# Row gathers of a graph layer, with and without a bound on their indices

## The chip, the cores and the metric

One core of a Trainium2 chip runs the whole program. The metric is the device time of one execution in microseconds (us), the median of several runs. The profile and the trace come from one further execution, taken by the hardware profiler.

## The reference, cut to what matters

There are 12,500 nodes with 64 features, and 212,500 edges sorted by their destination (`dst`), each with 64 features of its own. Every index in `src` and `dst` lies between 0 and 12,499.

```python
h = jnp.maximum(_layernorm(x, axis=-1), 0.0)
msg_in = jnp.concatenate([h[src], edge_attr_64], axis=1)
msg = relu(msg_in @ W_pre + b_pre)
z_sum = segment_sum(msg, dst, num_segments=num)
deg = segment_sum(ones, dst, num_segments=num)
z = z_sum / maximum(deg, 1.0)[:, None]
out = x + where(deg[:, None] > 0, relu(z @ W_up + b_up) + h, h)
```

## The kernel before

The edges are worked through in 415 chunks of 512 (`CHUNK`), and 20 edges are left for a tail. A step is 5 chunks (`U`), so there are 83 steps. For each chunk a tile `comb[u]` of 128 partitions x 4 x 128 is filled: SP loads the edge features into its right half (line 281), and POOL (GpSimd) fetches the left half, `h[src]`, with 4 indirect DMAs of 128 rows each (line 386). One row is 64 floats, 256 bytes. The index of each row comes from a column of an int32 tile in SBUF.

- In the first three steps (60 gathers) the rows come from `x` in HBM, and DVE and ACT normalize them in place. Meanwhile DVE and ACT work out `h` for all nodes, and SP stores it as `h_table`.
- From step 3 on (1,600 gathers) the rows come from `h_table`. A hardware loop on POOL runs over the steps.
- After the loop POOL gathers the 20 rows of the tail (line 406), and reads a flag. If an edge lies outside its window, a slow general path follows (its gather is at line 420); with these inputs it is not taken.

What happens to a chunk then: PE turns `comb[u]` (line 576), ACT copies it out of PSUM (`comb_t`, line 492), PE multiplies by `W_pre` (line 582), DVE adds the bias with a maximum (`msg`, line 815), PE multiplies by a one-hot matrix and so sums up the messages of 64 neighbouring nodes (line 592), and DVE adds this window to the accumulator `acc` (lines 829 and 831). PE goes by a fixed order: turn of chunk n, multiplication of n-1, sum of n-2. Once in each step PE, DVE and SP also finish 150 nodes.

What orders POOL: before the 4 gathers of a chunk it waits for `src_idx_set` (ACT has copied the chunk's 512 indices into `src_idx[u]`, line 488, which ACT does after the turn of the chunk 5 before) and for `turned` (PE has turned the chunk that last lay in `comb[u]`). There are 5 tiles `comb`, so POOL can be up to five chunks ahead. Within a chunk the 4 gathers follow each other with nothing between them but the write of one register.

An engine has a sequencer, which reads instructions ahead and writes registers, and the part that executes. [...]

Of the kernel before, what the change touches and what calls it, by code (L numbers as in the profile page):

```python
# [29 lines left out]
def gnn_kernel(nc, x, src, dst, edge, W_pre, b_pre, W_up, b_up, out):  # L30
# [3 lines left out]
    N, D = x.shape  # L34
# [64 lines left out]
    with ExitStack() as ctx:  # L99
# [3 lines left out]
        def sem(name):  # L103
            return ctx.enter_context(nc.semaphore(name))
# [121 lines left out]
        h_in = [sem(f"h_in{u}") for u in range(U)]  # L226
# [4 lines left out]
        tail_h_in = sem("tail_h_in")  # L231

        g_in, g_h_in, g_turned, g_evac, g_mult = sem("g_in"), sem("g_h_in"), sem("g_turned"), sem("g_evac"), sem("g_mult")
# [131 lines left out]
        @block.gpsimd  # L365
        def _(pool):
            steps = [0]

            def step(ins):
                steps[0] += 1  # L370
                ins.then_inc(pool_prep, 1)
                pool.wait_ge(pool_prep, steps[0])

            step(pool.memset(ident[:, :], 0.0))
            pool.affine_select(out=ident[:, :], in_=ident[:, :], compare_op=ALU.not_equal, fill=1.0,
                               base=0, pattern=[[-1, P]], channel_multiplier=1).then_inc(consts_made, 1)
            pool.iota(iota[:, 0:WIN], pattern=[[1, WIN]], base=0, channel_multiplier=0,
                      allow_small_or_imprecise_dtypes=True).then_inc(consts_made, 1)

            pool.iota(base_min[:, :], pattern=[[FIN, STEPS]], base=-(LAG - 1) * FIN, channel_multiplier=0  # L380
                      ).then_inc(consts_made, 1)

            def gather(u, table, index):
                pool.sem_inc(gathers_begun, 1)
                for j in range(J):
                    pool.indirect_dma_start(  # L386
                        out=comb[u][:, j, 0:D], out_offset=None, in_=table[:, :],
                        in_offset=bass.IndirectOffsetOnAxis(ap=index[:, j:j + 1], axis=0),
                        bounds_check=N - 1).then_inc(h_in[u], 16)

            pool.wait_ge(first_src_in, 16)
            for u in range(U):
                gather(u, x, first_src[:, u, :])
            pool.wait_ge(src_cols_done, 4 + 1)
            for i in range(1, RAW):
                for u in range(U):
                    pool.wait_ge(turned, i * U + (u - U + 1))
                    gather(u, x, src_cols[:, i, u, :])
            pool.wait_ge(h_stored, 16 * PIECES)
            with pool.Fori(RAW, STEPS) as i:  # L400
                for u in range(U):
                    pool.wait_ge(src_idx_set, i * U + (u - RAW * U + 1))
                    pool.wait_ge(turned, i * U + (u - U + 1))
                    gather(u, h_table, src_idx[u])
            pool.wait_ge(tail_in, 16 * 4)
            pool.indirect_dma_start(
                out=tail_comb[:, 0:D], out_offset=None, in_=h_table[:, :],
                in_offset=bass.IndirectOffsetOnAxis(ap=tail_src[:, 0:1], axis=0),
                bounds_check=N - 1).then_inc(tail_h_in, 16)

            pool.wait_ge(flag_ready, 1)
            flag = pool.value_load(n_outside[0:1, 0:1], min_val=0, max_val=FLAG_MAX)
            with pool.If(flag > 0):
                pool.wait_ge(onehot_ready, CHUNKS)
                pool.iota(iota[:, :], pattern=[[1, GN]], base=0, channel_multiplier=0,
                          allow_small_or_imprecise_dtypes=True).then_inc(iota_wide, 1)
                with pool.Fori(0, GT) as t:
                    pool.wait_ge(g_in, 48 * t + 48)
                    pool.sem_inc(gathers_begun, 1)
                    pool.indirect_dma_start(  # L420
                        out=comb[0][0:GE, 0, 0:D], out_offset=None, in_=h_table[:, :],
                        in_offset=bass.IndirectOffsetOnAxis(ap=g_src[:, 0:1], axis=0),
                        bounds_check=N - 1).then_inc(g_h_in, 16)
            with pool.Else():
                pool.nop()

# [571 lines left out]
```

## Time and profile before

| | |
|---|---|
| median of 3 runs | 2278.15 us (2277.98 to 2280.39) |
| span of the profiled execution | 2684.0 us |
| POOL busy | 1689.9 us, 63% of the span |
| PE busy | 1492.6 us, 56% |
| DVE busy | 966.0 us, 36% |
| ACT busy | 366.5 us, 14% |
| mean granted TensorE clock | 0.705 |

The profile page has a span of 2684.0 us for the profiled execution, 405.9 us more than the median of the runs that were only timed; it gives no other time of that execution. So busy shares and waits have to be read with care: a duration of one record can be used, but the sum of all waits belongs to the profiled execution only.

A row of the timeline has start, duration, engine, line, operation, the tiles written and read, and in brackets how long the engine sat idle before it and what released it. "issue" is a wait for nothing that the profile shows, "remote" one for a releaser that it doesn't know. POOLq is the sequencer of POOL.

### The profile page before, as it was taken

The numbers are of one execution on the slowest core, as the hardware profiler recorded it, in microseconds if no ns is written. First come the engines' busy times: TensorE is split into PE (matmuls) and PEld (weight loads), VectorE is DVE, ScalarE is ACT, GpSimd is POOL, SyncE is SP. The second block draws the span as 40 slices with busy tenths as digits, with TensorE's granted clock in tenths as the row PEclk, the third lists the DMA queues.
The fourth block names the chain that finished last, engine by engine and source line by source line (L and its number), as shares of the span: only waits on it lengthen the run. The fifth ranks groups of instructions, "written<-read, shape, count | busy, mean of one in ns | idle before, by whom it ended". The sixth has DMA issues, their size and how long they took to land.

```text
span 2684.0 us, 36139 instructions
## 1 busy us (share of the span) xinstructions
PE 1492.6 (56%) x9009; PEld 1412.8 (53%) x9009; DVE 966.0 (36%) x2800; ACT 366.5 (14%) x1011; POOL 1689.9 (63%) x1669
## 2 busy tenths in 40 slices
PE   0455565655555655555646555555555655655656
PEld 0455554555554655555645555555555545645545
DVE  2543333333333333333333333333333333333334
ACT  3331111111111111111111111111111111111111
POOL 3466666666666666666656666666666666666663
PEclk9776676676677677767666677776776676677667
DMA  1322121212122211112212121122221111221111
GB/s 57 103 53 45 44 53 44 46 44 45 44 49 47 48 44 44 44 44 47 49 40 49 44 44 44 44 47 46 48 46 44 44 44 45 50 50 44 44 45 40
DMA packets 316544, 127.02 MB, mean 47 GB/s; under 512 B 288537, under 2 KB 288803, under 8 KB 316363
## 3 DMA queue, kind: packets, MB, share of 16 engines
q1 hardware_dynamic: 263376, 72.35, 11.5%
q0 software_dynamic: 53152, 54.51, 9.2%
q8 instruction: 5, 0.08, 0.0%
q14 instruction: 11, 0.08, 0.0%
HBM read 120.31 MB, written 6.40 MB: 47 GB/s over the span
## 4 chain that ended last, share of the span: by engine, by line
another core or an unknown queue 30%; PE 29%; issue 19%; DVE 9%; DVEq 4%; DMA 4%; SPq 4%; ACT 1%; ACTq 0%
PE bank L582 12%; PE bank L592 10%; PE bank L576 6%; DVEq L820 3%; DVE deg_win L826 3%; DMA comb<-in_edge_attr_dram 2%; DMA acc<-in_dst_dram 2%; DVE acc L829 1%; SPq L273 1%; SPq L281 1%; DVE msg L815 1%; ACT comb_t L492 1%; DVE x_area L844 1%; PE bank L600 1%
## 5 line engine op out<-in xcount | busy, mean ns | idle before, releaser
L386 POOL DMA_INDIRECT comb<-h_table,src_idx x1600 | 1626.5, 1017 | 878.2 <-issue 481.7
L592 PE MATMUL bank<-onehot,msg 128*128 128x64 f32 x3320 | 621.5, 352 | 696.0 <-DVE acc L829 440.7
L592 PEld LDWEIGHTS bank<-onehot,msg 128*128 128x128 f32 x3320 | 597.3, 270 | 732.2 <-issue 644.9
L582 PE MATMUL bank<-w_pre,comb_t 128*128 128x128 f32 x3320 | 624.0, 348 | 168.4 <-ACT comb_t L492 100.4
L815 DVE TENSOR_TENSOR msg<-bank,b_neg 128x512 f32<-128x512 f32 x415 | 286.2, 690 | 1132.8 <-remote 601.9
L582 PEld LDWEIGHTS bank<-w_pre,comb_t 128*128 128x128 f32 x3320 | 572.6, 259 | 196.9 <-ACT comb_t L492 118.4
L576 PE MATMUL bank<-ident,comb 128*128 128x128 f32 x1660 | 348.2, 348 | 256.1 <-DMA comb<-in_edge_attr_dram 225.6
L576 PEld LDWEIGHTS bank<-ident,comb 128*128 128x128 f32 x1660 | 265.2, 197 | 270.1 <-DMA comb<-in_edge_attr_dram 201.9
L488 ACT ACTIVATE src_idx<-src_cols 128x4 int32 x400 | 81.8, 205 | 2184.7 <-remote 1347.3
L826 DVE TENSOR_REDUCE deg_win<-onehot 128x64 f32<-128x256 f32 x415 | 245.4, 591 | 51.3 <-issue 23.0
L829 DVE TENSOR_TENSOR acc<-acc,bank 128x64 f32 x415 | 90.6, 218 | 424.5 <-remote 375.8
L492 ACT ACTIVATE comb_t<-bank 128x512 f32<-128x512 f32 x415 | 240.2, 579 | 11.3 <-remote 10.3
L808 DVE TENSOR_TENSOR onehot<-iota,rel_cols 128x256 f32<-128x256 f32 x415 | 174.8, 421 | 14.1 <-issue 8.5
L831 DVE TENSOR_TENSOR acc<-acc,deg_win 128x64 f32 x415 | 94.6, 228 | 2.7
L386 POOL DMA_INDIRECT comb<-in_x_dram,src_cols x40 | 41.0, 1024 | 77.4 <-PE bank L576 63.6
L600 PE MATMUL bank<-w_up,x_area 128*75 128x65 f32 (+1 forms) x328 | 56.3, 265 | 1.5 <-ACT x_area L498 1.5
L601 PE MATMUL bank<-b_last,x_area 128*75 128x65 f32 (+1 forms) x328 | 55.8, 263 | 0.0
L600 PEld LDWEIGHTS bank<-w_up,x_area 128*75 128x75 f32 (+1 forms) x328 | 44.2, 182 | 1.6 <-issue 1.6
L601 PEld LDWEIGHTS bank<-b_last,x_area 128*75 128x75 f32 (+1 forms) x328 | 43.8, 180 | 0.0
L498 ACT ACTIVATE x_area<-acc 128x300 f32 (+1 forms) x82 | 36.9, 452 | 15.3 <-DVE acc L831 7.0
L565 PE MATMUL bank<-ident,acc 83*128 83x83 f32 x40 | 6.1, 348 | 47.1 <-ACT acc L465 47.1
L565 PEld LDWEIGHTS bank<-ident,acc 83*128 83x128 f32 x40 | 5.6, 227 | 47.3 <-issue 47.1
(92 smaller groups left out, 245.8 us busy)
## 6 DMA issues: line engine op xcount, KB each, us to landing
comb<-in_edge_attr_dram SPq DMA_DIRECT2D x415, 128.0 KB
comb<-h_table,src_idx POOLq DMA_INDIRECT x1600
x_area<-in_x_dram SPq DMA_DIRECT2D x4, 781.2 KB
h_table<-h_nodes SPq DMA_DIRECT2D x4, 781.2 KB
x_area<-in_x_dram SPq DMA_DIRECT2D x80, 37.5 KB
x_area<-h_table SPq DMA_DIRECT2D x80, 37.5 KB
out_dram<-x_area SPq DMA_DIRECT2D x80, 37.5 KB
acc<-in_src_dram SPq DMA_DIRECT2D x1, 830.0 KB
```

The costliest lines, as they stand in the source:

```text
L386: pool.indirect_dma_start(out=comb[u][:, j, 0:D], out_offset=None, in_=table[:, :], in_offset=bass.IndirectOffsetOnAxis(ap=index[:, j:j + ...
L492: act.activation(comb_t[SLOT[u]][:, :, :], ps_t[SLOT[u]][:, :].rearrange("p (j e) -> p j e", j=J), ACT.Copy).then_inc(evacuated, 1)
L576: last = pe.transpose(ps_t[SLOT[u]][:, j * P:(j + 1) * P], comb[u][:, j, :], ident[:, :])
L582: last = pe.matmul(ps_m[SLOT[u]][:, j * F:(j + 1) * F], comb_t[SLOT[u]][:, j, :], w_pre[:, :], start=True, stop=True)
L592: last = pe.matmul(ps_w[:, 0:WIN], msg[SLOT[u]][:, j, :], onehot[u][:, j, :], start=(j == 0), stop=(j == J - 1))
L600: pe.matmul(o, sums[:, 0, q, 0:p], w_up[:, :], start=True, stop=False)
L601: last = pe.matmul(o, sums[:, 1, q, 0:p], b_last[:, :], start=False, stop=True)
L808: dve.tensor_tensor(onehot[u][:, :, :], iota[:, 0:WIN].unsqueeze(1).broadcast_to([P, J, WIN]), rel.unsqueeze(2).broadcast_to([P, J, WIN]), ...
L815: dve.tensor_tensor(msg[SLOT[u]][:, :, :], ps_m[SLOT[u]][:, :].rearrange("p (j f) -> p j f", j=J), b_neg[:, :].unsqueeze(1).broadcast_to([ ...
L826: dve.tensor_reduce(deg_win[:, :], onehot[u][:, :, :].rearrange("p j w -> p w j"), AX.X, ALU.add).then_inc(deg_summed, 1)
L829: dve.tensor_tensor(z, z, ps_w[:, 0:WIN], ALU.add).then_inc(added, 1)
L831: dve.tensor_tensor(deg, deg, deg_win[:, :], ALU.add).then_inc(deg_added, 1)
```

## The change

At the three places where the kernel gathers rows, the argument `bounds_check` (the largest index allowed, N - 1 = 12,499) is replaced by None. The order of instructions on every engine stays the same. [...] Each gather has the same rows, bytes, destination and semaphore as before.

```diff
@@ gather(u, table, index): four for each chunk
                         in_offset=bass.IndirectOffsetOnAxis(ap=index[:, j:j + 1], axis=0),
-                        bounds_check=N - 1).then_inc(h_in[u], 16)
+                        bounds_check=None).then_inc(h_in[u], 16)
@@ the tail's 20 rows
                 in_offset=bass.IndirectOffsetOnAxis(ap=tail_src[:, 0:1], axis=0),
-                bounds_check=N - 1).then_inc(tail_h_in, 16)
+                bounds_check=None).then_inc(tail_h_in, 16)
@@ the general path, which isn't taken
                         in_offset=bass.IndirectOffsetOnAxis(ap=g_src[:, 0:1], axis=0),
-                        bounds_check=N - 1).then_inc(g_h_in, 16)
+                        bounds_check=None).then_inc(g_h_in, 16)
```

## Rows read from the trace of the kernel before

**Rows 1.** Page, span and part 1: busy us, share of the span, instructions.
```profile
span 2684.0 us, 36139 instructions
...
PE 1492.6 (56%) x9009; PEld 1412.8 (53%) x9009; DVE 966.0 (36%) x2800; ACT 366.5 (14%) x1011; POOL 1689.9 (63%) x1669
```

**Rows 2.** Timeline of POOL, 1200 to 1232: two waits, and eight gathers in a row.
```profile
1207.66 1.01 POOL L386 DMA_INDIRECT comb<-h_table,src_idx  x1 [0.30 <-issue]
1210.98 1.01 POOL L386 DMA_INDIRECT comb<-h_table,src_idx  x1 [2.31 <-ACT src_idx L488]
1212.29 1.01 POOL L386 DMA_INDIRECT comb<-h_table,src_idx  x1 [0.30 <-issue]
...
1220.18 1.01 POOL L386 DMA_INDIRECT comb<-h_table,src_idx  x1 [0.30 <-issue]
1223.89 1.01 POOL L386 DMA_INDIRECT comb<-h_table,src_idx  x1 [2.70 <-ACT src_idx L488]
```

**Rows 3.** Groups of POOL by shape: count, busy us, mean ns, idle before and releasers.
```profile
L386 POOL DMA_INDIRECT comb<-h_table,src_idx x1600 | 1626.5, 1017 | 878.2 <-issue 481.7 <-ACT src_idx L488 379.2 <-PE bank L576 10.9
L386 POOL DMA_INDIRECT comb<-in_x_dram,src_cols x40 | 41.0, 1024 | 77.4 <-PE bank L576 63.6 <-issue 11.6 <-remote 2.2
L386 POOL DMA_INDIRECT comb<-in_x_dram,first_src x20 | 20.5, 1023 | 7.8 <-issue 7.8
L406 POOL DMA_INDIRECT tail_comb<-h_table,tail_src x1 | 1.0, 962 | 0.3 <-issue 0.3
```

**Rows 4.** Timeline around 1200: a turn on PE, and ACT's copies behind it.
```profile
1200.22 0.61 PE L576 MATMUL bank<-ident,comb 128*128 128x128 f32 x4
...
1202.61 0.21 ACT L488 ACTIVATE src_idx<-src_cols 128x4 int32 x1 [7.32 <-remote]
1202.72 0.58 ACT L492 ACTIVATE comb_t<-bank 128x512 f32<-128x512 f32 x1
```

**Rows 5.** Timeline of POOL, head: last gathers from x, first from h_table.
```profile
87.47 1.01 POOL L386 DMA_INDIRECT comb<-in_x_dram,src_cols  x1 [57.40 <-PE bank L576]
...
147.40 1.01 POOL L386 DMA_INDIRECT comb<-in_x_dram,src_cols  x1 [0.30 <-issue]
150.88 1.01 POOL L386 DMA_INDIRECT comb<-h_table,src_idx  x1 [2.48 <-remote]
```

**Rows 6.** Timeline, 2650 to the end: the last gather of the loop, the tail's.
```profile
2652.17 1.01 POOL L386 DMA_INDIRECT comb<-h_table,src_idx  x1 [0.30 <-issue]
...
2653.48 0.96 POOL L406 DMA_INDIRECT tail_comb<-h_table,tail_src  x1 [0.30 <-issue]
```

**Rows 7.** Same timeline, after the last gather: PE works off the chunks that wait.
```profile
2662.04 0.61 PE L576 MATMUL bank<-ident,comb 128*128 128x128 f32 x4
...
2662.48 1.06 PE L582 MATMUL bank<-w_pre,comb_t 128*128 128x128 f32 x8
...
2663.38 1.00 PE L592 MATMUL bank<-onehot,msg 128*128 128x64 f32 x8
...
2664.22 0.60 PE L576 MATMUL bank<-ident,comb 128*128 128x128 f32 x4
...
2666.93 0.61 PE L576 MATMUL bank<-ident,comb 128*128 128x128 f32 x4
```

**Rows 8.** Line 386: durations in ns (min/median/max), first and last start in us.
```profile
L386 POOLq MOVE  x1660: 29/29/29, 2.9 to 2649.1; - x185
L386 POOL DMA_INDIRECT comb<-h_table,src_idx x1600: 1004/1010/1258, 150.9 to 2652.2; - x178
L386 POOL DMA_INDIRECT comb<-in_x_dram,src_cols x40: 1004/1010/1272, 87.5 to 147.4; - x40
```

## The prediction

> **What bounds the kernel now.** I began with the page's busy shares, which look as if nothing bounded this kernel: POOL 63%, PE 56%, DVE 36% [rows 1]. But the span, 2684.0 us, is 405.9 us over the median of the timed runs, 2278.15 us, so the first question is what the timed runs do without. I read the timeline of POOL next. Where POOL does not wait, a gather's record is 1.01 us long and the next one starts 0.30 us after its end. Seven gathers from 1212.29 to 1220.18 are six intervals in 7.89 us, or 1.315 us each [rows 2]. At other places POOL sits idle 2.31 or 2.70 us, released by ACT's copy of the indices [rows 2]. Over the whole loop the 1,600 gathers have 1626.5 us busy and 878.2 us idle before them [rows 3]. The usual 0.305 us each are 488 us of that idle time, so 390 us were real waits. The span less these waits is 2294 us, within 0.7% of the median of the timed runs.
>
> The waits come from late signals. A turn on PE ends at 1200.83, but ACT's copy that waits for it starts only at 1202.61, and the profile names no releaser that it knows [rows 4]. Such pauses are most of what ACT and then POOL wait for, and PE does not work in them. I take them to belong to the profiled execution. A second sum bears this out: the first gather from `h_table` starts at 150.88 [rows 5]; 1,600 gathers at 1.315 us are 2104.0 us; and from the start of the tail's gather at 2653.48 to the end of the span there are 30.5 us [rows 6]. Together 150.9 + 2104.0 + 30.5 = 2285.4 us, 0.3% over the median (the end is drawn out by the same pauses). So in a timed run POOL makes one gather after another with no wait worth naming from 150 us on, and everything else hides behind it.
>
> How far behind is the next engine? After the last gather PE has several chunks ready and works them off without pauses: turns start at 2662.04, 2664.22 and 2666.93, 2.2 us apart, or 2.7 us with the step's projection between them [rows 7]. POOL needs 4 x 1.315 = 5.26 us for a chunk. POOL could get almost twice as fast before PE at this clock takes over, so whatever a gather loses or gains shows in full, 1,600 times. One ns per gather is 1.6 us, or 0.07%. What a measurement of this kernel can tell from no change is about 0.2%, 4.6 us, and that is 2.8 ns per gather.
>
> **The change part by part.** It moves nothing. It removes two things.
>
> First, the register write in front of each gather: 1,660 at 29 ns [rows 8], 48 us if they were on the path. [...] The last register write at line 386 starts at 2649.1 and the last gather of the loop at 2652.17 [rows 6, 8]: the sequencer is about three gathers ahead, and the idle time between two records is 0.30 us before the first gather of a chunk just as between the others [rows 2]. The gather in progress hides the write; I count 0. Its cover is gone only where POOL has waited, since the sequencer then starts from the wait: in a timed run that is the start of a step's gathers in the head, some six places, together under 1 us.
>
> Second, the test of the indices itself, inside the 1.315 us of a gather. No row shows a gather without a bound, so I bound it. The nearest row for what depends on the number of rows is the tail's gather: 20 rows took 962 ns where 128 take 1010 (median) [rows 3, 8]. So 108 further rows, with their index, test, address and descriptors, cost 48 ns, 0.44 ns each, and the test of a row can be only a part of that. One end is therefore 0: 1,600 x 0 = 0. The other end is all of the 48 ns: 76.8 us. The test may also have a part that is paid once per gather (fetching the bound, deciding whether any row was out of it), which this difference does not show and which would sit in the 962 ns that both have; this can push the gain over 48 ns. I take the middle, 24 ns, because a test is one of several things done to a row, and a fixed part adds to it: 1,600 x 24 ns = 38.4 us. No row is nearer to one end than to the other. Of the 60 gathers of the head I count none: the first 20 are followed by a wait of 57.40 us, and the 40 after them by one of 2.48 us for the table to be stored [rows 5], which 40 x 24 ns = 1.0 us only lengthens.
>
> [...]
>
> The sum: 2278.15 - 0 - 38.4 = 2239.8, so 2240 us in a timed run. In terms of the profiled execution, the gathers of the loop become 38 us shorter as well, but its waits for late signals take most of this up, so I expect its span to fall by less (2684 to between 2650 and 2684), and it says little.
>
> **The rivals.**
>
> *The test costs nothing that shows.* [...] For it speaks that 962 of the 1010 ns do not depend on the number of rows [rows 3, 8], so most of a gather is something other than looking at indices. Against it speaks that only 2.8 ns are needed to leave this case. It gives 2278 us, at best 2277 with the places at which POOL waited. [...]
>
> *The fixed part is large.* [...] Then more than 48 ns go; with twice that, 96 ns, it is 153.6 us and 2125 us. Nothing in the trace speaks for it but that it isn't excluded by the equal 962 ns.
>
> *Slower: without a bound the gather takes another way that is longer.* The place is the same 1.01 us, and it decides from +2.8 ns on. Records of line 386 scatter from 1004 to 1258 ns with a median of 1010 [rows 8]. A step of 20 ns would be 32 us, 2310 us; the longest record as the rule, +248 ns, would be 397 us. Against it: less is asked of the engine, and neither the rows nor the bytes change. A collision of faster gathers with the edge loads is no such rival, since the rate of the data changes by under 2%.
>
> *The register write is on the path after all* in timed runs: 1,600 x 29 ns = 46 us, 2232 us, from the first part alone. The last write's lead of 3 us [rows 6, 8] speaks against it. It falls into the forecast's range and sign.
>
> **How the numbers follow.** Forecast (a gain between 2.8 and 57 ns per gather, from whichever part): 0.46, and with it 2187 to 2273.5 us. Large fixed part: 0.07, below that. No change that shows: 0.38, 2273.5 to 2282.7. Slower: 0.09. The range that leaves out no more than 2 in 10 runs from 2190 to 2283: it leaves out the large fixed part, the slower case, and the edge of the forecast's own range. The forecast's own range is 2187 to 2273. Faster by over 0.2%: 0.46 + 0.07 = 0.53; within it 0.38; slower 0.09.
>
> **What would show it.** In the profile after, the median record of line 386 and the distance of two gathers without a wait decide everything: about 0.986 and 1.291 us for the forecast, 1.010 and 1.315 for no change, above them for slower. The register writes at line 386 must be gone. The tail's gather says which part the test had: if its 962 ns fall as much as the 1010, the cost was fixed; if they stay, it was per row. The gaps of 0.30 us should stay; if they shrink instead of the record, the test lay behind the record's end. The prediction is wrong at its base if the time falls by less or more than 1,600 times the change of that distance, because then POOL was not what the timed runs wait for.

## The result and the profile after

The changed kernel takes 2179.89 us (2177.73 to 2182.54, 4 runs) where the kernel before takes 2279.22 us: a ratio of 0.9566, 95% interval 0.9554 to 0.9577, 99.3 us less. 2240 us were forecast with a range down to 2190, so the sign was right, and the size was two and a half times what I had worked out.

The page of after, its span and part 1, to be held against [rows 1]:

```profile
span 2175.9 us, 34478 instructions
...
PE 1434.8 (66%) x9009; PEld 1381.3 (63%) x9009; DVE 974.8 (45%) x2800; ACT 368.7 (17%) x1011; POOL 1584.9 (73%) x1669
```

This profiled execution has a span 4.0 us under the median, so the pauses that drew out the profiled execution of before are not here. POOL's groups by shape in after, which answer to [rows 3] (count, busy us, mean ns, idle before and its releasers):

```profile
L386 POOL DMA_INDIRECT comb<-h_table,src_idx x1600 | 1524.7, 953 | 487.9 <-issue 487.6 <-PE bank L576 0.3
...
L406 POOL DMA_INDIRECT tail_comb<-h_table,tail_src x1 | 0.9, 902 | 0.3 <-issue 0.3
```

In the loop POOL waits 0.3 us in all for another engine; everything else of its idle time is the 0.305 us behind each gather. Line 386 in after, which answers to [rows 8]: durations in ns (min/median/max), first and last start. There is no MOVE any more: the page of after has 1,661 instructions fewer than that of before, which are the 1,660 MOVE records of [rows 8] and one at the tail's line 406.

```profile
L386 POOL DMA_INDIRECT comb<-h_table,src_idx x1600: 941/947/1190, 145.1 to 2156.4; - x178
```

And POOL's timeline where [rows 2] were read, five intervals in 6.25 us, 1.25 us each (947 ns and the gap make 1.252):

```profile
1214.40 0.95 POOL L386 DMA_INDIRECT comb<-h_table,src_idx  x1 [0.30 <-issue]
1215.65 0.94 POOL L386 DMA_INDIRECT comb<-h_table,src_idx  x1 [0.31 <-issue]
...
1220.65 0.95 POOL L386 DMA_INDIRECT comb<-h_table,src_idx  x1 [0.31 <-issue]
```

So the record went from 1010 to 947 ns, the gap stayed, and 1,600 x 63 ns = 100.8 us is the measured 99.3 us to within 1.5 us. The page's chain of work that ended last, in shares of the span, now says so itself (POOL's gathers 66%, the gaps between them most of the 24% of issue):

```profile
POOL 66%; issue 24%; DMA 3%; SPq 2%; POOLq 2%; DVE 2%; PE 1%; ACT 0%; DVEq 0%; ACTq 0%
```

What had to be found out: which part of the change the 63 ns come from, whether they are paid per row or per gather, why the 48 ns that I took for the rows' whole share were too few, and how much nearer the next limit has come.

### The profile page after: what moved, and what is told of

Same layout as the page of the kernel before. It is cut to its first block, busy times and chain, and to the rows that moved or that the text cites. A ratio compares the mean times of both kernels' runs of the same rounds, so it can differ in the third digit from the quotient of the medians.

```text
span 2175.9 us, 34478 instructions
## 1 busy us (share of the span) xinstructions
PE 1434.8 (66%) x9009; PEld 1381.3 (63%) x9009; DVE 974.8 (45%) x2800; ACT 368.7 (17%) x1011; POOL 1584.9 (73%) x1669
## 4 chain that ended last, share of the span: by engine, by line
POOL 66%; issue 24%; DMA 3%; SPq 2%; POOLq 2%; DVE 2%; PE 1%; ACT 0%; DVEq 0%; ACTq 0%
POOL comb L386 66%; DMA comb<-in_edge_attr_dram 2%; SPq L273 1%; DMA comb<-in_x_dram,src_cols 1%; SPq L271 0%; POOLq L402 0%; POOLq L400 0%; PE bank L582 0%; POOLq L384 0%; POOLq L403 0%; PE bank L576 0%; DVE e_stats L712 0%; DMA comb<-h_table,src_idx 0%; ACT acc L437 0%; PE bank L592 0%
## 5 line engine op out<-in xcount | busy, mean ns | idle before, releaser
L386 POOL DMA_INDIRECT comb<-h_table,src_idx x1600 | 1524.7, 953 | 487.9 <-issue 487.6
L576 PE MATMUL bank<-ident,comb 128*128 128x128 f32 x1660 | 340.8, 341 | 674.0 <-DMA comb<-h_table,src_idx 616.6
L576 PEld LDWEIGHTS bank<-ident,comb 128*128 128x128 f32 x1660 | 224.0, 171 | 723.7 <-issue 558.7
L582 PE MATMUL bank<-w_pre,comb_t 128*128 128x128 f32 x3320 | 631.5, 354 | 3.6 <-ACT comb_t L492 3.4
L582 PEld LDWEIGHTS bank<-w_pre,comb_t 128*128 128x128 f32 x3320 | 588.4, 266 | 6.0 <-ACT comb_t L492 5.3
L592 PEld LDWEIGHTS bank<-onehot,msg 128*128 128x128 f32 x3320 | 563.1, 255 | 1.7 <-DVE msg L815 1.6
L592 PE MATMUL bank<-onehot,msg 128*128 128x64 f32 x3320 | 557.0, 327 | 1.3 <-DVE acc L829 1.3
```

The costliest lines, as they stand in the source:

```text
L386: pool.indirect_dma_start(out=comb[u][:, j, 0:D], out_offset=None, in_=table[:, :], in_offset=bass.IndirectOffsetOnAxis(ap=index[:, j:j + ...
L576: last = pe.transpose(ps_t[SLOT[u]][:, j * P:(j + 1) * P], comb[u][:, j, :], ident[:, :])
L582: last = pe.matmul(ps_m[SLOT[u]][:, j * F:(j + 1) * F], comb_t[SLOT[u]][:, j, :], w_pre[:, :], start=True, stop=True)
L592: last = pe.matmul(ps_w[:, 0:WIN], msg[SLOT[u]][:, j, :], onehot[u][:, j, :], start=(j == 0), stop=(j == J - 1))
```

## The experiments

My theory after the result: the test lies inside the gather's record, and is paid once per gather. I took the record for the making of the gather's descriptors, which no trace shows; what they show is that the data move later: behind the 96 waits of more than 2.5 us in before, a gather's first packet of 2,048 bytes starts 0.70 to 0.86 us after the end of its record. The rivals: the register write on POOL's sequencer costs part or all of it, or the test is paid per row. All the edits below are made to the kernel after, so the tail's single gather has no bound in any of them; a gather's group is named by its median record. The kernel before, timed again beside each group of runs, had medians of 2272.3 to 2275.9 us, up to 7 us under the 2279.2 of the first comparison, and the unbounded gathers of 128 rows in these runs have median records of 942 to 944 ns where nothing is mixed, not 947.

### The test without the register writes

```diff
+            bound = pool.alloc_register("bound")
+            pool.reg_mov(bound, N - 1)
...
-                        bounds_check=None).then_inc(h_in[u], 16)
+                        bounds_check=bound).then_inc(h_in[u], 16)
```

> The kernel after, but each gather of a chunk (line 386) has the bound of 12,499 again, taken from a register that POOL writes once before the first gather. So the test is back and the 1,660 register writes stay away. If the test inside the making of the descriptors costs the 62 ns per gather, the median record is 1.010 us again and the time 2279 us. If the register write (29 ns on POOL's sequencer) costs 29 ns of the 62 by being on the path, the record falls to about 0.98 us and the time is 2279 - 46 = 2233 us. If the write is the whole of it, 2180 us.

Measured: 2274.51 us, ratio to before 1.0006 (0.9996 to 1.0016). The trace has 34,479 instructions, one more than that of after and 1,660 fewer than that of before. Removing 1,660 register writes while the bound stays changes nothing that shows. POOL's groups by shape in this kernel:

```profile
L389 POOL DMA_INDIRECT comb<-h_table,src_idx x1600 | 1617.4, 1011 | 487.6 <-issue 486.4 <-ACT src_idx L491 0.6 <-PE bank L579 0.6
```

This row does a second service. The kernel does the work of before, gather by gather, and its profiled execution has a span of 2269.8 us with 1.2 us of waits for other engines, where that of before had 390 [rows 3]. The pauses were that one execution's.

### The register writes without the test

```diff
                 for j in range(J):
+                    pool.reg_mov(bound, N - 1)
                     pool.indirect_dma_start(
```

> The kernel after (no bound), with the register write of 12,499 put back in front of each gather, though no gather reads it. If only the test costs, the record is 0.947 us and the time 2180 us. If the write is on the path, 29 ns x 1,600 more: 2226 us. If the write is the whole difference: 2279 us.

Measured: 2173.38 us, 0.9558 (0.9542 to 0.9574), as the kernel after, with a median record of 944 ns. But this run did not test what it was made for. The first lines of the pages, of after and then of this kernel:

```profile
span 2175.9 us, 34478 instructions
```
```profile
span 2172.9 us, 34478 instructions
```

The number of instructions is the same, and the trace has no MOVE at the line of the write, where before had 1,660. Writes that no gather reads did not reach the program that ran, so what was timed is the kernel after once more. It serves as that in what follows, since it ran on the same chip as `reg_once`.

The first run is enough by itself. `reg_once` differs from before by the register writes and by the tail's one gather, and without them it is 1.8 us slower, which is within the noise. It differs from after only by the bound in the gathers (and its one write), and that is 2274.51 - 2173.38 = 101.1 us. So all of the gain that can be seen is in the gather's own handling of a bound. Whether a register write would cost something between gathers without a bound, no run shows.

### How many rows a gather has

Only the first 64, 16 or 20 rows are fetched in the gathers of the loop, with and without the bound; the rest of the gathered rows is missing. Shown is the edit for 64 rows without it; the others have another number, or `bounds_check=N - 1`.

```diff
-                        out=comb[u][:, j, 0:D], out_offset=None, in_=table[:, :],
-                        in_offset=bass.IndirectOffsetOnAxis(ap=index[:, j:j + 1], axis=0),
+                        out=comb[u][0:rows, j, 0:D], out_offset=None, in_=table[:, :],
+                        in_offset=bass.IndirectOffsetOnAxis(ap=index[0:rows, j:j + 1], axis=0),
...
-                    gather(u, h_table, src_idx[u])
+                    gather(u, h_table, src_idx[u], 64)
```

> The kernel before, but each of the 1,600 gathers of the loop fetches only the first 64 of its 128 rows (the other half of comb keeps what the first three steps left there, so half of the gathered data is missing). If a gather costs 0.44 ns for each row, as the tail's gather let me estimate, the record is 1010 - 28 = 982 ns and the time 2279 - 45 = 2234 us. If rows cost nothing, 1010 ns and 2279 us. If they cost more than the tail's gather showed, it is below that.

> The same with 64 rows and no bound. If the test is paid once for each gather, the record is again 63 ns under the bounded one (919 against 982 ns) and the time 99 us under it. If it is paid per row, the difference halves: 31 ns and 50 us.

> With the bound, and 16 of the 128 rows in each gather of the loop (seven eighths of the gathered data are missing), one row for each of the 16 DMA engines. By 0.44 ns per row the record is 1010 - 49 = 961 ns and the time 2279 - 79 = 2200 us.

> 16 rows and no bound. Paid once per gather: 63 ns less than with the bound (898 ns), 99 us. Paid per row: an eighth, 8 ns and 12 us. [...]

> With the bound, and 20 of the 128 rows in each of the 1,600 gathers of the loop (the rest of the gathered data is missing), the size of the tail's gather. If the tail's single record of 962 ns was typical for 20 rows, the median is 962 ns, and then 16 rows with 893 ns and 20 rows with 962 ns stand on two sides of a step. If it was not, the 20 rows lie on the line of the runs with 16, 64 and 128 rows (893, 952 and 1010 ns), at about 898 ns, and the row cost of 0.44 ns in my sum came from a record that a first or last gather draws out.

> The same without a bound: 55 ns less than with it, as with 16 rows, if the price of the bound is per gather; the tail's records gave 60 ns between the kernels before and after, but from 895 to 966 ns between kernels whose tail gather is the same.

The rows of the line of the gathers (min/median/max ns), in the order just named:

```profile
L386 POOL DMA_INDIRECT comb<-h_table,src_idx x1600: 945/952/1210, 147.0 to 2162.6; - x178
```
```profile
L386 POOL DMA_INDIRECT comb<-h_table,src_idx x1600: 893/899/1152, 145.9 to 2087.1; - x178
```
```profile
L386 POOL DMA_INDIRECT comb<-h_table,src_idx x1600: 888/893/1143, 146.6 to 2072.7; - x178
```
```profile
L386 POOL DMA_INDIRECT comb<-h_table,src_idx x1600: 832/838/1097, 145.2 to 1993.7; - x178
```
```profile
L386 POOL DMA_INDIRECT comb<-h_table,src_idx x1600: 948/962/1365, 147.9 to 2174.0; - x178
```
```profile
L386 POOL DMA_INDIRECT comb<-h_table,src_idx x1600: 875/892/1203, 146.0 to 2068.6; - x178
```

The last column is the difference of the two times divided by 1,600. With 64 and 16 rows the times are of two runs each, with 20 rows of one, and the 128 rows are `reg_once` and `write_only`.

| rows | with bound, ns (us) | without, ns (us) | price of the bound by median records, ns | by times, ns |
|---|---|---|---|---|
| 16 | 893 (2093.4) | 838 (2015.7) | 55 | 49 |
| 20 | 962 (2196.0) | 892 (2089.7) | 70 | 66 |
| 64 | 952 (2184.2) | 899 (2110.3) | 53 | 46 |
| 128 | 1010 (2274.5) | 944 (2173.4) | 66 | 63 |

The two prices differ because up to 8% of the records are over 60 ns longer than the median, and those without a bound more often (8% of them with 16 rows, against 4% with a bound): with 16 rows the means are 900 and 851 ns, 49 apart, where the medians are 55 apart. What the kernel gains goes by the means and the times.

Most of the price is paid once per gather. With 16 rows it is 78 us of time, where a price per gather asked for 99 us and one per row for 12. The theory of a price per row alone falls. But the price is not quite the same for all sizes either: it is some 15 ns higher with 128 rows than with 16 or 64 (11 to 13 ns by the medians), and the 74 us with 64 rows lie in the middle between the two expectations, 99 and 50. It does not grow in a line, being no higher with 64 rows than with 16, and what the last 15 ns are, no run shows.

The table also shows what a row costs. From 16 to 128 rows it is (944 - 838) / 112 = 0.95 ns without a bound, and (1010 - 893) / 112 = 1.04 ns with one. I had worked with 0.44, so my expectations of 982 and 961 ns for 64 and 16 rows with the bound were 30 and 68 ns too high. The 20 rows of the tail do not lie on this line: they take 962 ns where the line gives 897. They are no shorter gather of the same kind. Each gather of 20 rows leaves ten packets of two rows (512 bytes) in the trace, and gathers of 16, 64 and 128 rows leave sixteen packets with data. Why they are ten, and why such a gather takes longer, no run shows. My second expectation for the 20 rows (on the line, at 898 ns) was wrong; the first, a step, was right. The tail's record as such is also a poor witness: the same gather of 20 rows without a bound, once in each kernel, took from 882 to 966 ns.

### Error or skip

```diff
-                        bounds_check=None).then_inc(h_in[u], 16)
+                        bounds_check=N - 1, oob_is_err=False).then_inc(h_in[u], 16)
```

> The kernel before, but a row out of bounds would be skipped where before it is an error (no index here is out of bounds). If the cost is the comparison of the indices, the record stays 1.010 us and the time 2279 us. If it is the error handling, the record falls towards 0.947 us and the time towards 2180 us. [...]

Measured: 2251.73 us, 0.9906 (0.9889 to 0.9922), median record 997 ns. So 13 ns of the price belong to the mode in which a row out of bounds is an error. Neither 1010 nor 947 ns came: the record fell, but by a fifth of the way. The other 50 ns come with the bound in either mode, and what the engine does in them no run shows.

The same mode without a bound:

> The kernel after (no bound), with the mode in which a row out of bounds would be skipped instead of being an error. With a bound this mode's record was 997 ns against 1010. If the 13 ns are the error handling of a gather that has a bound, they are gone without one: 944 to 947 ns, 2174 to 2180 us. If they belong to the error mode whether or not there is a bound, the record falls to about 932 ns and the time by 1,600 x 13 ns = 21 us to 2155 us.

Measured: 2174.53 us, 0.9564 (0.9548 to 0.9579), median record 944 ns. The unbounded gathers of `write_only` have 944 ns too; so the error mode costs nothing where there is no bound to test.

### Bounded and unbounded gathers mixed

```diff
-                        bounds_check=None).then_inc(h_in[u], 16)
+                        bounds_check=N - 1 if j % 2 else None).then_inc(h_in[u], 16)
```

> Of the four gathers of a chunk, the second and the fourth keep the bound, the first and the third have none. If each gather pays for its own test and POOL's gathers are the path, the records fall into two groups (1.010 and 0.947 us) in turn, and the time is the middle: (2279 + 2180) / 2 = 2230 us. If the two ways cost something to switch between (code or state fetched anew), both groups are longer and the time is above 2230, up to 2279 or beyond. If the pace is set by something that the four gathers of a chunk share, one bounded gather in a chunk costs as much as four, and the time is 2279 us.

Measured: 2234.41 us, 0.9824 (0.9808 to 0.984). The gathers of the two kinds take turns with two durations, as POOL's timeline in this kernel shows:

```profile
1199.29 0.95 POOL L386 DMA_INDIRECT comb<-h_table,src_idx  x1 [0.30 <-issue]
1200.54 1.03 POOL L386 DMA_INDIRECT comb<-h_table,src_idx  x1 [0.31 <-issue]
1201.87 0.94 POOL L386 DMA_INDIRECT comb<-h_table,src_idx  x1 [0.30 <-issue]
1203.12 1.03 POOL L386 DMA_INDIRECT comb<-h_table,src_idx  x1 [0.30 <-issue]
```

But the bounded ones take 1028 ns, not 1010, and the time is about 10 us over the middle of the two pure kernels beside it, (2274.51 + 2173.38) / 2 = 2223.9. I formed a side theory of a price per change of kind and halved the changes:

```diff
+                        bounds_check=N - 1 if j >= 2 else None).then_inc(h_in[u], 16)
```

> Of the four gathers of a chunk the first two have no bound and the last two have it: as many bounded ones as in the run with every second one, but half as many changes from one kind to the other. There the bounded gathers took 1028 ns where a row of bounded ones takes 1010. If the 18 ns are paid at each change to a bounded gather, the third now has 1028 ns and the fourth 1010, and the time is 400 x 18 ns = 7 us under that of the run with every second one, 2227 us. If they have to do with the place or with mixing as such, both have 1028 ns and the time stays at 2234 us.

Measured: 2249.93 us, 0.9896 (0.988 to 0.9913), slower than with twice as many changes. The timeline:

```profile
1204.74 0.96 POOL L386 DMA_INDIRECT comb<-h_table,src_idx  x1 [0.31 <-issue]
1206.01 1.03 POOL L386 DMA_INDIRECT comb<-h_table,src_idx  x1 [0.30 <-issue]
1207.35 1.02 POOL L386 DMA_INDIRECT comb<-h_table,src_idx  x1 [0.30 <-issue]
1208.67 0.96 POOL L386 DMA_INDIRECT comb<-h_table,src_idx  x1 [0.30 <-issue]
```

Both bounded gathers take 1025 ns, and the unbounded ones 965 instead of 944 to 947. The price per change is refuted, and "both 1028" is only half of it, since here the unbounded ones pay too. Why a mixture costs more stays open; what is shown is that the two tried here cost 10 and 26 us more than the mean of their parts.

### How near the next limit is

One gather for each chunk of the loop in place of four; three quarters of the gathered rows are missing, and PE's wait is counted to match.

```diff
-                for j in range(J):
+                for j in range(count):
...
-                    gather(u, h_table, src_idx[u])
+                    gather(u, h_table, src_idx[u], 1)
```

> The kernel after with one gather for each chunk of the loop in place of four (three quarters of the gathered data are missing; all else is done). POOL then needs 1.25 us for a chunk. The burst behind the last gather of before showed PE at 2.2 to 2.7 us a chunk, so PE and the chain through ACT and DVE take over: 400 chunks x 2.5 to 3.5 us + 145 + 20 us, 1170 to 1570 us. If it stays above 2000 us, something other than POOL was close behind the gathers all along.

Measured: 1505.09 us, one run, inside the expected 1170 to 1570. The 400 gathers of the loop start from 144.7 to 1471.7 us, 3.32 us a chunk, and POOL now waits for ACT:

```profile
L386 POOL DMA_INDIRECT comb<-h_table,src_idx x400 | 376.9, 942 | 951.3 <-ACT src_idx L488 927.2 <-issue 20.4 <-PE bank L579 3.7
```

The rest of the kernel needs 3.3 us for a chunk, more than the 2.2 to 2.7 us of the burst [rows 7], which had its edges loaded already (here PE waits 297 us for edges). POOL needs 4 x 1.252 = 5.0 us in the kernel after, so I estimate that a gather could still lose a third before anything else shows. The estimate is rough: this run moves a quarter of the gathered bytes, and its granted TensorE clock was 0.887, where after had 0.781.

### A version that beats both

If POOL is the path from the first gather of the table on, everything that delays that gather is paid in full. SP's queue in after, from its timeline (start, us):

```profile
1.77 0.25 SPq L268 DMA_DIRECT2D acc<-in_src_dram  x1
2.06 10.13 SPq L271 DMA_DIRECT2D base_row<-in_dst_dram  x1
12.24 29.09 SPq L273 DMA_DIRECT2D base_row<-in_dst_dram  x1
...
44.20 39.94 SPq L281 DMA_DIRECT2D comb<-in_edge_attr_dram  x5
```

SP is held for 29 us at the load of a single number (line 273) behind the load of `src` (line 268), and again for 40 us at the first edges behind the load of `dst` (line 278). POOL's timeline meanwhile:

```profile
86.85 0.95 POOL L386 DMA_INDIRECT comb<-in_x_dram,src_cols  x1 [58.14 <-PE bank L576]
```

The loads of `src` and `dst` have 83 partitions of 10,240 bytes. The trace has their 83 packets one behind the other, 0.41 us apart, from 9.8 to 43.8 us for `src`; a packet takes 0.39 us (median), and the next one starts at most 0.08 us after its end. That such a load goes over one DMA engine was my guess. I cut each load in two, and doubled the counts that ACT and DVE wait for:

```diff
-            sp.dma_start(src_f.bitcast(i32), src_steps).then_inc(src_in, 16)
+            for a, b in ((0, 80), (80, STEPS)):
+                sp.dma_start(src_f[a:b].bitcast(i32), src_steps[a:b]).then_inc(src_in, 16)
...
-            sp.dma_start(dst_f.bitcast(i32), dst_steps).then_inc(dst_in, 16)
+            for a, b in ((0, 80), (80, STEPS)):
+                sp.dma_start(dst_f[a:b].bitcast(i32), dst_steps[a:b]).then_inc(dst_in, 16)
```

> The kernel after, with the loads of src and dst (83 partitions of 10 KB each) cut into 80 and 3 partitions, and nothing else changed. In the trace of after, POOL stands idle for 58 us of the head, until PE's first turn, which waits for the edges; SP is held up for 10 and 29 us at the loads of base_row behind the load of src, which takes 42 us for 830 KB. If that load goes over one DMA engine because 83 is a prime, and blocks the others' queues, it takes a few us now, SP is free, the first turn is 30 to 45 us earlier and the time 2135 to 2150 us. If the head is bound by the work of DVE and ACT on the node table or by DMA volume, it gains under 10 us.

Measured: 2126.09 us (2124.11 to 2127.83), 0.9341 of before (0.9325 to 0.9357), some 50 us under the kernel after, where I had expected 2135 to 2150. SP's queue and POOL in this kernel:

```profile
1.76 0.67 SPq L269 DMA_DIRECT2D acc<-in_src_dram  x2
...
3.41 8.00 SPq L274 DMA_DIRECT2D base_row<-in_dst_dram  x1
...
15.59 12.79 SPq L283 DMA_DIRECT2D comb<-in_edge_attr_dram  x5
```
```profile
36.32 0.97 POOL L388 DMA_INDIRECT comb<-in_x_dram,src_cols  x1 [7.57 <-PE bank L578]
...
93.27 0.94 POOL L388 DMA_INDIRECT comb<-h_table,src_idx  x1 [0.30 <-issue]
```

POOL's long wait fell from 58.1 to 7.6 us, and the loop starts at 93.3 us where it started at 145.1: 51.8 us earlier, which is the whole gain. It was over my 30 to 45. The packets of `src` now overlap, and the last one starts at 13.9 us where it started at 43.5. Only 83 and 80 + 3 partitions were run; that it lies in 83 being a prime, no run shows.

## Why the prediction was right or wrong

- **What bounds the kernel: right.** A page on which no engine was busy more than 63% belonged to a kernel whose timed runs wait for POOL from the first gather of `h_table` on. The gain is the change of the distance between gathers times 1,600, as the prediction's last test asked.
- **The distance to the next limit: too large.** I had PE at 2.2 to 2.7 us a chunk and POOL "almost twice as fast"; the rest of the kernel took 3.3 us, so the factor is nearer 5.26 / 3.32 = 1.6. The forecast did not hang on it.
- **The register writes at 0: right,** by `reg_once`, which drops them and keeps the bound. (The lead of the last write is 3.07 us, 2.3 gathers and not three.)
- **The size of the test's term, 24 ns per gather: wrong.** It measures 63 ns. This is the step that failed, and it failed in two places. I took the rows' share of a gather from the tail's record, a single one and of another kind (20 rows, ten packets); with the bound, 112 further rows cost 117 ns and not the 48 that 108 rows seemed to cost. And I let the test sit in the rows' share, with the part paid once per gather as an addition, where it is the other way round: 49 of the 63 ns are there with 16 rows. The rule "half of the rows' share", with the share put right, would have given 58 ns, close to the 63, and that would have been luck, since most of the price does not depend on the rows. A gather has over 800 ns that no row explains, and the question to ask was what the bound does to those.
- **The rival that comes nearest is the large fixed part,** to which I gave 0.07. Its place, a part paid once per gather, is the one found, at the low end of its size (63 ns of "over 48"). In which way a gather pays it, no run shows. The reason against it, that nothing in the trace spoke for it, was no reason: nothing could, since every gather in that trace had a bound.
- **The test for the parts, the tail's gather, was no test.** It fell from 962 to 902 ns and so pointed to a fixed price, which is true, but equal tail gathers scatter by more than that.
- **What spoke for no change,** that 962 of the 1010 ns did not depend on the number of rows, did not make the test free. 64 rows take 61 ns more than 16 (899 against 838 ns), so a further row does cost something, about 1 ns, and 49 of the 63 ns of the bound lie in what 16 rows cost already.
- **The other rivals:** no change and slower did not come; the nearest neighbour on that side is the mixture of both kinds, whose gathers cost up to 21 ns more than those of their own kind (965 against 944 ns).
- **The profiled span** fell from 2684 to 2175.9 us where I expected 2650 or more. I had taken the pauses for a property of profiling; they were of one execution.

## What to carry to other kernels

Hold the profiled span against the timed runs first; if they differ, multiply the undisturbed interval of each engine's repeated work by its count, and see which product is the timed one. A cost inside one instruction can have a part per instruction and a part per row (of the bound's 63 ns, 49 are there with 16 rows), and the second must be taken from many records at two sizes of the same kind, never from a tail's single one, and by means or times where a few records are much longer than the rest; where only the bounded form is in the trace, the range must reach as far as the fixed part allows. With indices that are known to be good, gather without a bound: here it is worth 63 of 1315 ns. And when an experiment adds something that nothing reads, count its records in the trace before its time is believed.

## What the runs showed of the hardware that I had not expected

- An indirect DMA of 256-byte rows without a bound costs POOL 838 ns for 16 rows and 944 to 947 for 128, plus 0.30 us until the next one starts: under 1 ns a row on about 1.13 us. Its bound costs 53 to 70 ns more by the median records (46 to 66 by the times), of which 13 are the error mode (1010 against 997 ns, with 128 rows).
- A gather of 20 rows (892 ns) takes 54 ns more than one of 16, nearly as much as one of 64 (899).
- Bounded and unbounded gathers in one loop slow each other: 1025 to 1028 ns against 1010, and in one order 965 against 944. The reason is open.
- Two loads over 83 partitions moved their rows one after another (0.41 us apart for `src`), and SP was held for 29 and 40 us at the loads behind them; in 80 and 3 partitions these holds were 8 and 13 us, and the kernel gained 50 us.
